# q and k of an attention decoder as float16 pairs packed by head

## The edit

q and k are scaled by 16 (in the weights and biases; the exponential's scale undoes it) and split into a float16 large part and the float16 rest. `split` holds k's and q's two parts. Four DMAs put them into `apart`, in which the four partitions that hold one dimension of four heads come to hold the four pairings of parts for one head. A score matmul contracts these 32 rows in one float16 pass over the 64 columns of one head; four of them take the place of one float32 matmul of 256 columns. The rounding to the large part is on ACT, the rest on DVE; in layer 0 both stand behind the work of the middle of the step. The clearing DMA is issued ahead of those into `apart`. Subtraction, exponential and values hand over by PSUM bank (eight heads) instead of by tile (sixteen). Expert weights get a tile of their own instead of the place of `apart`.

```diff
-        qkT = sb("qkT", [P, 2, 2, COLS])
-        apart = sb("apart", [P, 2, 2, SLOTS, COLS])
+        qk32 = sb("qk32", [P, 2 * COLS])
+        split = sb("split", [P, 2, 4, COLS], F16)
+        apart = sb("apart", [P, 2, SLOTS, 2, COLS], F16)
...
 # SyncE
+                if F is not None and F.least > 1:
+                    sp.wait_ge(p_s, 2 * F.n - 1)
+                if N is not None:
+                    sp.dma_start(cleared[N.n], zero[...]).then_inc(zeroed, 16)
                 if F is not None:
                     f = F.n
-                    sp.wait_ge(a_qk if F.layer else d_qk, f + 1 - (UNITS if F.layer else 0))
-                    for s in range(SLOTS):
-                        sp.dma_start(apart[s::SLOTS, par, :, s, :], qkT[s::SLOTS, par, :, :]).then_inc(apart_in[par], 16)
+                    for part, of in enumerate((slice(0, 4, 2), slice(0, 4, 3), slice(1, 3), slice(1, 4, 2))):
+                        if part == 0:
+                            sp.wait_ge(a_qk, f + 1)
+                        elif part == 1:
+                            sp.wait_ge(d_lo, f + 1)
+                        sp.dma_start(apart[part::4, par, :, :, :], split[:, par, of, :]).then_inc(apart_in[par], 16)
...
 # ScalarE
-                act.wait_ge(p_shift, 2 * n + t + 1)
-                if U.least:
-                    act.wait_ge(p_pv, 2 * n + t - 1)
-                nc.scalar.activation(probT[:, t, :], kq_ps, ACT.Exp, scale=SCALE).then_inc(a_exp, 1)
+                for bank in range(2):
+                    of = slice(bank * 512, bank * 512 + 512)
+                    act.wait_ge(p_shift, 4 * n + 2 * t + bank + 1)
+                    if U.least and bank == 0:
+                        act.wait_ge(p_pv, 2 * n + t - 1)
+                    nc.scalar.activation(probT[:, t, of], kq_ps[:, of], ACT.Exp, scale=SCALE / QK_SCALE ** 2).then_inc(a_exp, 1)
...
+            def large_qk(F, par):
+                f = F.n
+                if F.layer:
+                    act.wait_ge(p_qk, f + 1)
+                else:
+                    act.wait_ge(d_qk, f + 1)
+                if F.least > 1:
+                    act.wait_ge(p_s, 2 * f - 3)
+                if F.layer == 1:
+                    for i in range(2):
+                        last = nc.scalar.activation(split[:, par, 2 * i, :], m1[:, i * COLS:(i + 1) * COLS],
+                                                    ACT.Identity, bias=cols[:, i:i + 1])
+                else:
+                    last = nc.scalar.activation(split[:, par, 0::2, :], k_and_q(m1 if F.layer else qk32[:, :]), ACT.Copy)
+                last.then_inc(a_qk, 1)
...
                 if F is not None and F.layer:
-                    ...                              # act.wait_ge(p_s, 2 * f - 1), then qkT <- m1
+                    large_qk(F, par)
                 if V is not None:
                     exponentials(V, 1)
                 if G is not None:
                     ...                              # xT
+                if F is not None and F.layer == 0:
+                    large_qk(F, par)
...
 # VectorE
+                nc.vector.tensor_scalar(wqkv[:, :, 0:2, :], wqkv[:, :, 0:2, :], QK_SCALE, None, ALU.mult).then_inc(qk_scaled, 1)
...
+            def small_qk(F, par):
+                dve.wait_ge(a_qk, F.n + 1)
+                if F.layer == 1:
+                    for i in range(2):
+                        last = nc.vector.scalar_tensor_tensor(
+                            out=split[:, par, 2 * i + 1, :], in0=m1[:, i * COLS:(i + 1) * COLS], scalar=cols[:, i:i + 1],
+                            in1=split[:, par, 2 * i, :], op0=ALU.add, op1=ALU.subtract)
+                else:
+                    last = nc.vector.tensor_tensor(split[:, par, 1::2, :], k_and_q(m1 if F.layer else qk32[:, :]),
+                                                   split[:, par, 0::2, :], ALU.subtract)
+                last.then_inc(d_lo, 1)
...
                 if F is not None and F.layer == 0:
                     dve.wait_ge(d_rope, 3 * f + 3)
-                    if F.least > 1:
-                        dve.wait_ge(p_s, 2 * f - 1)
-                    nc.vector.tensor_tensor(qkT[:, par, :, :].rearrange("p a c -> p (a c)"), rope_a[:, :], rope_b[:, :],
-                                            ALU.add).then_inc(d_qk, 1)
+                    if F.least:
+                        dve.wait_ge(d_lo, f)
+                    nc.vector.tensor_tensor(qk32[:, :], rope_a[:, :], rope_b[:, :], ALU.add).then_inc(d_qk, 1)
+                if F is not None and F.layer:
+                    small_qk(F, par)
                 if C is not None:
                     maxima(C, 0)
                 if B is not None:
                     ...                              # rc, on
+                if F is not None and F.layer == 0:
+                    small_qk(F, par)
...
 # TensorE
             def partial(ps, which, par, t, later, first):
-                for bank in range(2):
-                    g = bank + 2 * later
-                    of = slice(32 * g, 32 * g + 32)
-                    for b in range(2):
-                        last = mm(ps[64 * b:64 * b + 64, bank * 512 + later * 256:bank * 512 + later * 256 + 256],
-                                  qkT[of, par, which, tok(t, b)], apart[of, par, 1 - which, :, tok(t, b)],
-                                  start=first, stop=True, skip_group_check=True)
+                for s in range(SLOTS):
+                    for bank in range(2):
+                        g = bank + 2 * later
+                        of = slice(32 * g, 32 * g + 32)
+                        at = bank * 512 + later * 256 + s * SEQ
+                        for b in range(2):
+                            last = mm(ps[64 * b:64 * b + 64, at:at + SEQ],
+                                      apart[of, par, s, which, tok(t, b)], apart[of, par, s, 1 - which, tok(t, b)],
+                                      start=first and s == 0, stop=True, skip_group_check=True)
...
             # shifted: p_shift after every eight heads; values: waits for a_exp at every eighth head
             # the next unit's transposes into m1:
                         else:
-                            pe.wait_ge(a_qk, F.n - UNITS + 1)
+                            pe.wait_ge(d_lo, F.n + 1)
```

More of the change, by code:

```diff
@@ L34 @@
 SCALE = HD ** -0.5
+QK_SCALE = 16.0
 EXPERTS, HID = 8, 512
@@ L148, in decoder @@
         hs_lo = whole("hs_lo", [P, RING, HID], F16)
-        w1_parts = apart[:, :, :, :, :].rearrange("p a i h c -> p (a i h c)").bitcast(F16)
+        w1_parts = whole("w1_parts", [P, 2 * EXPERTS * HID], F16)
         w1_hi, w1_lo = (w1_parts[:, k * EXPERTS * HID:(k + 1) * EXPERTS * HID] for k in range(2))
@@ L208, in decoder @@
         d_rope, d_qk, v_ready = sem("d_rope"), sem("d_qk"), sem("v_ready")
+        qk_scaled, d_lo = sem("qk_scaled"), sem("d_lo")
         d_rc, d_on, d_res = sem("d_rc"), sem("d_on"), sem("d_res")
@@ L241, in unit, with k_and_q @@
             return Unit(layer, u, layer * UNITS + u, layer * UNITS + least) if 0 <= layer < LAYERS else None
+        def k_and_q(a):
+            return a.rearrange("p (a c) -> p a c", c=COLS)
         def pipeline(eng, step, drained):
@@ L295, in _ @@
             cleared = slots.rearrange("(n t p) d -> n p t d", p=P, t=CLEAR)
-            sp.wait_ge(setup_pool, 4)
+            sp.wait_ge(setup_pool, 3)
             def step(N, G, F, C, V, B, O, par):
+                if F is not None and F.least > 1:
+                    sp.wait_ge(p_s, 2 * F.n - 1)
+                if N is not None:
+                    sp.dma_start(cleared[N.n], zero[:, None, :].broadcast_to([P, CLEAR, DIM + 1])).then_inc(zeroed, 16)
                 if F is not None:
                     f = F.n
-                    sp.wait_ge(a_qk if F.layer else d_qk, f + 1 - (UNITS if F.layer else 0))
-                    for s in range(SLOTS):
-                        sp.dma_start(apart[s::SLOTS, par, :, s, :], qkT[s::SLOTS, par, :, :]).then_inc(apart_in[par], 16)
+                    for part, of in enumerate((slice(0, 4, 2), slice(0, 4, 3), slice(1, 3), slice(1, 4, 2))):
[4 more added lines that the diff above has]
+                        sp.dma_start(apart[part::4, par, :, :, :], split[:, par, of, :]).then_inc(apart_in[par], 16)
                 if N is not None and N.layer == 1 and N.least > UNITS + 1:
@@ L306, in step @@
                     sp.dma_start(ctxT[:, par, :], cv[N.u]).then_inc(ctx_in[par], 16)
-                if N is not None:
-                    sp.dma_start(cleared[N.n], zero[:, None, :].broadcast_to([P, CLEAR, DIM + 1])).then_inc(zeroed, 16)
             pipeline(sp, step, lambda k: None)
@@ L343, in _ @@
             nc.gpsimd.memset(zero[:, :], 0.0).then_inc(setup_pool, 1)
-            nc.gpsimd.memset(apart[:, :, :, :, :], 0.0).then_inc(setup_pool, 1)
-            pool.wait_ge(setup_pool, 4)
+            pool.wait_ge(setup_pool, 3)
             pool.wait_ge(c_in, 16)
@@ L541, in _ @@
```

(36 more changed lines are left out.)

## The computation

```python
for layer in (self_attn, cross_attn, ffn_attn):      # 16 heads, 8 wide
    q, k, v = heads(norm(x) @ Wq), heads(seen @ Wk), heads(seen @ Wv)   # seen: norm(x), or the context
    s = einsum('bhqd,bhkd->bhqk', q, k) / sqrt(8)    # + ALiBi in self_attn
    x = x + merge(einsum('bhqk,bhkd->bhqd', softmax(s), v)) @ Wo
x = x + moe_mlp(layernorm(x))                        # one expert of eight for each token
```

## Baseline

| | before |
|---|---|
| time of the profiled execution, us | 656.2 |
| span of the profile, us | 654.3 |
| granted TensorE clock, whole span | 0.907 |
| PE busy, 20 to 140 us (layer 0) | 109.27 of 120 |
| PE busy, 140 to 280 us | 137.11 of 140 |
| PE busy, 280 to 410 us | 128.09 of 130 |
| DVE busy, 20 to 140 / 140 to 280 / 280 to 410 us | 81.29 / 95.83 / 87.19 |
| ACT busy, the same | 41.24 / 64.50 / 73.28 |
| share of the 16 DMA engines, the same | 0.21 / 0.22 / 0.20 |
| granted clock, the same | 1.00 / 1.00 / 1.00 |
| PE waits in 20 to 140 us: for the DMA into `apart`, for DVE's maximum | 7.0 (once), 2.8 (5 times) |
| PE waits in 180 to 410 us: for the DMA into `apart`, for the exponential | 1.4 (4 times), 1.3 (7 times) |

### One profiled run, no edit

One profiled execution on the slowest core, in us unless ns is written; L12 is line 12 of the kernel. 1 busy time (PEld: TensorE's weight loads), 2 busy tenths in 40 slices (PEclk: granted clock), 3 DMA queues, 4 the chain that ended last, 5 costly groups with the idle time before them and its releaser, 6 DMA issues.

```text
span 654.3 us, 27659 instructions
## 1 busy us (share of the span) xinstructions
PE 521.0 (80%) x11284; PEld 371.5 (57%) x11285; DVE 415.1 (63%) x1144; ACT 270.3 (41%) x482; POOL 184.4 (28%) x273
## 2 busy tenths in 40 slices
PE   2489999999999999999999999994741077677760
PEld 1245666666666677666776777763641066565650
DVE  5557777777566666667665666546657255566662
ACT  1033343343344444444565665645410044444440
POOL 4511121121112122121111111002487623444450
PEclk9999999999999999999999999998655577787795
DMA  9801111111122222221111111100011111111119
GB/s 284 293 31 39 51 60 36 48 56 38 52 70 81 76 77 72 72 73 59 61 59 60 60 60 60 61 25 1 22 36 44 32 44 45 45 45 48 48 40 256
DMA packets 56168, 44.58 MB, mean 68 GB/s; under 512 B 6704, under 2 KB 53552, under 8 KB 55840
## 3 DMA queue, kind: packets, MB, share of 16 engines
q1 hardware_dynamic: 53536, 34.66, 17.7%
q0 software_dynamic: 2272, 4.67, 2.1%
q10 hardware_dynamic: 288, 4.19, 1.5%
HBM read 14.64 MB, written 16.28 MB: 47 GB/s over the span
## 4 chain that ended last, share of the span: by engine, by line
PE 58%; issue 10%; DVE 9%; POOL 8%; DMA 8%; SPq 4%; ACT 3%; POOLq 0%; DVEq 0%; ACTq 0%
PE psum L842 18%; PE psum L905 8%; POOL slots L395 6%; PE psum L891 6%; PE psum L962 5%; DMA apart<-qkT 5%; PE psum L849 5%; DVE mrow L567 3%; PE psum L970 3%; SPq L303 2%; PE psum L1067 2%; PE psum L954 2%; PE psum L922 2%; PE psum L1052 1%; PE psum L931 1%
## 5 line engine op out<-in xcount | busy, mean ns | idle before, releaser
L567 DVE TENSOR_REDUCE mrow<-psum 128x16 bf16<-128x1024 f32 x96 | 117.4, 1223 | 111.4 <-PE psum L842 110.9
L430 ACT ACTIVATE probT<-psum 128x1024 f32<-128x1024 f32 x96 | 98.3, 1024 | 104.7 <-PE psum L891 104.7
L842 PE MATMUL psum<-apart,qkT 32*64 32x256 f32 x3072 | 135.3, 403 | 6.5 <-DMA apart<-qkT 2.5
L891 PEld LDWEIGHTS psum<-own,mrow 64*64 64x64 bf16 x3072 | 55.9, 107 | 37.3 <-issue 37.3
L364 POOL TENSOR_TENSOR veps<-mom,eps 128x2 f32<-128x2 f32 x48 | 9.7, 203 | 218.2 <-DVE mom L598 218.2
L842 PEld LDWEIGHTS psum<-apart,qkT 32*64 32x64 f32 x3072 | 46.5, 131 | 43.3 <-issue 24.3
L905 PEld LDWEIGHTS psum<-probT,vb 128*18 128x18 f32 x3072 | 45.0, 97 | 38.5 <-issue 36.6
L891 PE MATMUL psum<-own,mrow 64*64 64x64 bf16 x3072 | 66.6, 194 | 0.0
L905 PE MATMUL psum<-probT,vb 128*18 128x64 f32 x3072 | 61.6, 221 | 1.7 <-ACT probT L430 1.7
L1041 PE MATMUL psum<-consts,xs 128*128 128x128 f32 x39 | 13.2, 339 | 52.3 <-DMA xs<-slots 27.7
L377 POOL TENSOR_TENSOR x<-x,rows 128x256 f32<-128x256 f32 (+1 forms) x32 | 24.3, 759 | 101.7 <-DVE xn L637 99.7
(11 more groups left out here) (135 smaller groups left out, 1004.3 us busy)
## 6 DMA issues: line engine op xcount, KB each, us to landing
apart<-qkT SPq DMA_DIRECT2D x192, 64.0 KB, 1.9
slots<-zero SPq DMA_DIRECT2D x48, 193.5 KB, 3.0
w<-in_w ACTq DMA_DIRECT2D x2, 2048.0 KB, 13.3
xs<-slots SPq DMA_DIRECT2D x39, 64.5 KB, 1.8
ctxT<-in_ctx SPq DMA_DIRECT2D x16, 128.0 KB, 2.7
y<-results SPq DMA_DIRECT2D x4, 512.0 KB, 6.1
out_x<-y SPq DMA_DIRECT2D x4, 512.0 KB, 4.9
results<-ys,result_row POOLq DMA_INDIRECT x39
```

The source lines that it names most:

```text
L430: nc.scalar.activation(probT[:, t, :], kq_ps, ACT.Exp, scale=SCALE).then_inc(a_exp, 1)
L567: nc.vector.tensor_reduce(mrow[:, t, :], qk_ps.rearrange("p (h s) -> p h s", h=HEADS), AX.X, ALU.max).then_inc(d_max, 1)
L842: last = mm(ps[64 * b:64 * b + 64, bank * 512 + later * 256:bank * 512 + later * 256 + 256], qkT[of, par, which, tok(t, b)], apart[of, par ...
L891: last = mm(kq_ps[of, h * SEQ:(h + 1) * SEQ], mrow[of, t, h:h + 1].broadcast_to([64, SEQ]), own[of, :], start=False, stop=True, skip_group ...
```

## A guess before measuring

PE was taken to bound the attention stage; 659.75 us less 16 us (0.5 us in 32 steps) gave about 644 us, with layer 0 and the first unit changing only a few microseconds. Range: 626 to 664 us, 8 times in 10.

## Timing with the edit

Slower: a run takes 1.8% more time than it did.

The changed kernel takes 670.75 us (median of four runs, 668.12 to 676.08) against 659.29 us before: a ratio of 1.0183, 95% interval 1.0112 to 1.0254. The profiled execution took 670.4 us, its span 668.2 us, 13.9 us more than before. The forecast was 644 us.

What follows compares the result with a forecast made beforehand.

Steps and rivals of the forecast that it cites:

- PE bounds the attention stage: Layers 1 and 2: PE is busy 137.11 of 140 us, at the upper clock level, and waits little.
- That cuts the streaming to a fraction but doubles the instructions: Each group of score matmuls: 16 float32 records of 256 columns become 32 of 64 columns in one float16 pass.
- a ceiling: Groups of 32 for values and subtraction, 0.57 and about 0.62 us, bound the new score group, estimated at 0.45 us.
- 0.68 us forecast: Saving in a step's score groups: 0.17 us saved four times.
- the 0.18 us a step set aside for waits on DVE and ACT: Part of the step's saving lost again: DVE gets 0.6 to 0.85 us more, ACT an extra exponential start.
- 0.5 us in 32 steps, 16 us: Net gain of the attention steps after some of the 0.68 us a step comes back as waits.
- the chain of the large part, the rest, four DMAs and their landing: Layer 0: next scores may start after some 9.8 us, the present step; gain or loss of a few microseconds.
- The first unit's later transfers: Start of the pipeline: the first unit's larger transfers, behind the initial loads, cost 1 or 2 us.
- The rival on the slower side: Groups stay at 0.57 us, layer 0 transfers land 1.7 us late in 15 steps: about 680 us; slower side 0.20.

## Afterwards

### Why the prediction was wrong

The main cause of the slowdown is the length of PE's program. The change doubled the score matmuls (64 more matmuls and 64 more weight loads in a step), and in the attention pipeline 10 of a layer's 16 steps run code that PE has not run before: eight are written out, and two are the first pass of a loop. That code comes through a DMA queue in pieces of 16 KB, 71 in the whole kernel where it was 56. PE ran out of it, mostly in the middle of matmul groups, and stalled 30 times, 29.1 us in all between 45 and 440 us, where there was no such stall before; each stall ended 1.2 to 1.6 us after a piece had landed. The new-code steps of layers 1 and 2 went from 8.50 and 8.01 us to 9.62 and 9.14 us, 22.5 us in 20 steps. The 12 steps that repeat a loop went from 7.99 and 7.81 to 6.66 and 6.61 us, a gain of 15.2 us. Layer 0 lost 1.9 us and the draining of the pipeline 2.6 us. The stalls are the largest part of the loss in new code, not all of it: in 170 to 430 us PE stalled 26.5 us for code and waited 11.2 us for the DMA into `apart`, and the granted clock, 1.00 before, was 0.95 in 140 to 280 us and 0.96 in 280 to 410 us.

Four runs bear this out from both sides. With half the score matmuls, at the same traffic and the same work elsewhere, the changed kernel took 628.05 us instead of 670.75 and stalled 3.2 us; its looped steps hardly moved (6.48 and 6.37 us). With the score matmuls of the old kernel cut in two and nothing else changed, that kernel took 684.29 us instead of 657.96 and stalled 11.4 us, again in new code alone. With half the traffic into `apart` the changed kernel still stalled 37.5 us, and with more bytes moved than in the changed kernel the old one kept its time (656.77 us) and did not stall. The last three are single runs.

Point by point:

- That PE bounds the attention stage was right for the kernel before, and for the loops after, where it is busy 34.00 of 34 us. In the new code of layer 2 it is busy only 54.16 of 70 us.
- "That cuts the streaming to a fraction but doubles the instructions" was right, but the price of the doubled instructions was looked for in the wrong place. The prediction asked only how fast PE can issue 32 short matmuls, took two other groups of 32 (0.57 and 0.62 us) as a ceiling, and estimated 0.45 us for a group that had taken 0.62. Its reason for the ceiling, that those groups stream more columns, does not hold for the subtraction, whose matmuls move 64 columns like the new scores. Measured was 0.30 us: the saving was 0.32 us four times a step, 1.3 us, against 0.68 us forecast: the term was half of what was measured. The looped steps show nearly all of it (1.33 and 1.20 us), so the 0.18 us a step set aside for waits on DVE and ACT hardly showed there.
- "0.5 us in 32 steps, 16 us" is the step that failed. The saving came in 12 of the 32 steps of layers 1 and 2. The other 20 run new code, where PE waited for its instructions, and they lost 1.1 us each. The prediction has no term for the supply of code. The trace before held a sign of it: 56 packets of 16 KB on the instruction queue, 13 of them in 313 to 373 us, where the code is new. These served 60/8.01 = 7.5 steps, 1.7 in a step. The changed one took 14 in 60 us, and with the old kernel's matmuls cut in two 15 came in 60 us, one in 4.0 us. An estimate from these: at that pace 1.7 pieces need 6.8 us, less than the old step of 8.01; the new step has 552 matmuls and weight loads for 424 (its matmul records counted twice), 1.3 times as many, and needs 8.8 us, more than the 6.6 us that the same step takes in the loop. Measured were 9.62 and 9.14 us. By this estimate the old kernel had little to spare.
- In layer 0 the chain of the large part, the rest, four DMAs and their landing was forecast at 9.8 us, no gain. It measured 9.49 us in the loop, where PE waited 1.0 us once a step for the DMAs into `apart`. The mechanism was right there: without two of the four DMAs that step takes 8.91 us. In its new code layer 0 went from 9.83 to 10.65 us.
- The first unit's later transfers cost nothing that lasted: its first scores start 2.4 us later, its output copy 0.2 us.
- The rival on the slower side was priced at 680 us, by groups that stay at 0.57 us and by late DMAs in layer 0. The sign came true by another mechanism; of its two conditions neither held, as a group took 0.30 us and layer 0 lost 1.9 us, not 26.

The Trainium skill ("Runtime: NRT & Kernel Launch", Instruction fetch mechanics) says that an engine's program is refilled in blocks of 16 KiB, 256 instructions, by the sequencer's own DMA queue. The 0.92 MB in 56 packets and the 1.16 MB in 71, 16 KB each, agree with the size of a block. By the same section the fetch is hidden because instructions are issued more slowly than they arrive; the runs here differ, as 32 matmuls and their weight loads go out in 0.30 us and in new code one piece came in some 4 us.

What drives the pace of one piece in some 4 us is open in part. A piece occupies its DMA engine for only a part of that time (1.9% of 16 engines for 14 pieces in 60 us, 1.3 us each), PE goes on 1.2 to 1.6 us after it has landed, and after a stall the next piece starts 1.0 us later at the earliest. No two of the 71 pieces start within 3.4 us of each other. What the sequencer does in the gaps no run shows. The handing over by bank of eight heads was not tried by itself.

### What to carry to other kernels

Before splitting matmuls into more and shorter ones, count the instructions of the steps that run only once, and the packets of the instruction queue that they take: here 15 more pieces of 16 KB cost more than a halved score group saved. A step that repeats in a loop and the same step written out are two different steps; compare them apart, as a mean over both hides a gain of 1.3 us and a loss of 1.1. A matmul group that breaks off in its middle, with "issue" as what ended the wait, pointed here to the supply of code and not to data; a packet of the instruction queue that lands just before the group goes on confirms it.

### What the runs showed of the hardware

- Thirty-two float16 matmuls of 32 rows by 64 columns by 64 columns on eight tiles of the array, each with its own weight load, took 0.30 us, 9.4 ns each. The Trainium skill ("TensorE: Matmul & The Clock Gate", Part 1, "Wait — 56ns, not 53.3ns?") says of small matmuls that their starts never stand closer than about 25 ns. Taken in turn on several tiles they stood closer here on average, and for them the measurement decides.
- The loop of two steps, some 1,100 PE instructions after the change, repeats almost without a fetch: one piece came in 32 us, where new code took 14 in 60 us.
- The clock fell after some of the stalls. In the changed kernel, PE idled 2.43 us for code in the middle of a group; the next groups ran at the lower level, 1.2 GHz (granted clock 0.50 in 309.6 to 315.0 us; PE's timeline, the start of layer 2's new code):

```profile
306.85 0.32 PE L889 MATMUL psum<-apart 32*64 32x64 f16 x22
309.59 0.36 PE L889 MATMUL psum<-apart 32*64 32x64 f16 x10 [2.43 <-issue]
309.89 1.06 PE L938 MATMUL psum<-own,mrow 64*64 64x64 bf16 x32
...
313.62 1.06 PE L954 MATMUL psum<-probT,vb 128*18 128x64 f32 x32
314.61 0.48 PE L889 MATMUL psum<-apart 32*64 32x64 f16 x32
```

  The values took 0.99 us (313.62 to 314.61) instead of 0.57. After the stall of 2.31 us that ended at 218.31 us the clock stayed at its upper level (1.00 in 216 to 222 us).
